# A two-half transformer sandwich on eight cores: every engine's order of work redrawn

**Profiler page.** How to read it: one execution, slowest core, us unless ns; L and a number is a source line. 1 busy time by engine, 2 the same in 40 slices (tenths; PEclk the granted TensorE clock), 3 DMA queues, 4 the chain that set the end, 5 groups by cost and what they waited for, 6 DMA issues and landing times.

```text
span 302.4 us, 4824 instructions; the slowest of 8 cores (295.8 to 302.4 us)
## 1 busy us (share of the span) xinstructions
PE 234.3 (77%) x1778; PEld 148.8 (49%) x1778; DVE 204.0 (67%) x480; ACT 171.2 (57%) x427; POOL 57.7 (19%) x56
## 2 busy tenths in 40 slices
...
DMA packets 9831, 12.12 MB, mean 40 GB/s; under 512 B 1025, under 2 KB 8266, under 8 KB 9674
## 3 DMA queue, kind: packets, MB, share of 16 engines
...
## 4 chain that ended last, share of the span: by engine, by line
DVE 34%; PE 33%; ACT 18%; issue 6%; DMA 5%; SPq 2%; POOL 0%; DVEq 0%; ACTq 0%; POOLq 0%
DVE area L1195 9%; ACT area L1628 7%; DVE neg_max L1302 4%; PE psum L793 4%; PE psum L530 4%; PE psum L736 3%; PE psum L776 3%; PE psum L827 3%; DMA staged_rows<-in_rows 3%; ACT L1430 2%; DMA query_stack<-split_scratch 2%; DVE area L1349 2%; ACT area L1637 1%; PE psum L922 1%; DVE area L1350 1%
## 5 line engine op out<-in xcount | busy, mean ns | idle before, releaser
L530 PE MATMUL psum<-cst,area 128*128 128x128 f32 x198 | 32.7, 295 | 18.6 <-DVE area L1120 6.4
L1708 POOL TENSOR_TENSOR area<-area 128x512 f32<-128x512 f32 x8 | 10.2, 1271 | 156.3 <-DVE area L1350 156.3
L530 PEld LDWEIGHTS psum<-cst,area 128*128 128x128 f32 x198 | 22.6, 147 | 29.5 <-ACT area L1628 8.0
L1575 ACT ACTIVATE area<-psum 128x1024 f32<-128x1024 f32 (+1 forms) x24 | 20.4, 880 | 16.3 <-PE psum L736 11.1
L1628 ACT ACTIVATE area<-psum,lmax,invn 128x128 f32<-128x128 f32 x64 | 28.5, 468 | 1.6 <-DVE lmax L1366 1.6
L1702 POOL TENSOR_TENSOR area<-area 128x512 f32<-128x512 f32 x16 | 21.3, 1336 | 40.5 <-DVE area L1195 19.2
L622 PE MATMUL psum<-area,cst 128*128 128x256 f32 x64 | 22.7, 492 | 7.7 <-DVE area L1203 7.7
L1302 DVE TENSOR_REDUCE neg_max<-psum 128x2 f32<-128x768 f32 (+3 forms) x22 | 23.6, 1120 | 5.5 <-PE psum L736 5.2
L1504 ACT ACTIVATE area<-area,colp 128x256 f32<-128x256 f32 x32 | 15.7, 504 | 17.7 <-DVE area L1195 15.7
L736 PE MATMUL psum<-bcst 128*128 128x128 bf16 x128 | 23.5, 281 | 0.0
L622 PEld LDWEIGHTS psum<-area,cst 128*128 128x128 f32 x64 | 14.8, 249 | 12.8 <-DVE area L1203 10.4
...
## 6 DMA issues: line engine op xcount, KB each, us to landing
wts<-in_wts SPq DMA_DIRECT2D x1, 3114.0 KB, 12.6
...
staged_ints<-in_ints SPq DMA_DIRECT2D x1, 576.0 KB, 12.3
...
```

Of the source, the lines that this page charges most:

```text
L530: ins = nc.tensor.transpose(ps[:, j * 128:(j + 1) * 128], src[:, j * 128:(j + 1) * 128], ident)
L1575: fn(head_probs(g, jk).rearrange("p i e n -> p e i n"), ps, ACT.Exp).then_inc(sem("exps"), 1)
```

**Timings so far.**

- time, median of 3 runs (lowest, highest): 304.38 us (303.0, 305.12)
- span of the profiled execution, slowest core: 302.4 us
- spans of the 8 cores: 295.8 to 302.4 us
- busy PE, PEld: 234.3, 148.8 us
- busy DVE: 204.0 us
- busy ACT: 171.2 us
- busy POOL: 57.7 us
- moved by DMA: 12.12 MB
- chain that ended last: DVE 34%, PE 33%, ACT 18%, issue 6%, DMA 5%

**Reference program.**

```python
def s6(u, xproj_w, dt_w, dt_b, A_log, D_p):
    x_dbl = u @ xproj_w.T
    dt, Bm, Cm = jnp.split(x_dbl, [DT_RANK, DT_RANK + DSTATE], axis=-1)
    dt = jax.nn.softplus(dt @ dt_w.T + dt_b)
    A = -jnp.exp(A_log)
    def step(h, inp):
        dt_t, B_t, C_t, u_t = inp
        dA = jnp.exp(dt_t[..., None] * A)
        h = dA * h + (dt_t * u_t)[..., None] * B_t[:, None, :]
        y = jnp.einsum('bdn,bn->bd', h, C_t)
        return (h, y)
    ...
def _forward(x, Wq, bq, Wk, bk, Wv, bv, Wo, bo, W_cross, shift_weights, gate):
    ...
    scores = (gt * scores_cross + (1.0 - gt) * scores_conv) * scale
    scores = jnp.where(causal[None, None], scores, -jnp.inf)
    attn = jax.nn.softmax(scores, axis=-1)
    out = jnp.einsum('bhqk,bkhd->bqhd', attn, V).reshape(b, s, H * hd)
    return out @ Wo.T + bo
    ...
def _layer(x, wqkv, qs, ksc, wo, lg, lb, w1, b1, w2, b2):
    ...
    o = local_attention(q, k, v)
    x = x + o.transpose(0, 2, 1, 3).reshape(b, n, INNER) @ wo
    ...
```

**Modification.** Each engine's string in `ORDER` is rewritten, with new PSUM banks. Half 0's units of the gated attention (`mx`, `z`, `z_in`, `u_in`, `r_in`) stand among half 1's scans. SP's fetches stand in another order: `wts_window` is the 7th of the transfers instead of the last, ahead of `colp` and `bcst`; `rows` is the second. `l_vals` has five slots instead of four and `inv_sum` four instead of two, and `lv` has other waits. `zeros` goes to the head of the list of preparation.

```diff
 def preparation():
 
-    return [("SP", "fetch", i) for i in range(len(FETCHES))] + [
+    return [("POOL", "zeros")] + [("SP", "fetch", i) for i in range(len(FETCHES))] + [
         ("PE", "dt_fold"), ("DVE", "dt_folded"), ("ACT", "decay_exp"), ("DVE", "decay"), ("DVE", "skip"), ("DVE", "bias_split"), ("SP", "bias_rows"),
-        ("POOL", "zeros"), ("DVE", "halved"), ("DVE", "bias_operands"), ("PE", "bias_products"), ("DVE", "score_bias"), ("DVE", "ffw"),
+        ("DVE", "halved"), ("DVE", "bias_operands"), ("PE", "bias_products"), ("DVE", "score_bias"), ("DVE", "ffw"),
         ("ACT", "gate_sig"), ("DVE", "mix"), ("PE", "mix_products"), ("DVE", "mixed"), ("DVE", "scales"), ("POOL", "tables"), ("PE", "shift_products"), ("DVE", "hidden_bias"), ("DVE", "scaled_w1")]
...
     "PE": """
-        2.dt_fold@0 0.xr_turn@1 1.xr_turn@2 0.bc@1 0.dt@2 1.bc@0 1.dt@3 0.c_spread.0@1 0.c_spread.1@4 0.c_spread.2@2 0.c_spread.3@5 0.c_spread.4@6
-        0.c_spread.5@7 0.b_spread.0@0 0.b_spread.1@3 0.b_spread.2@0 0.b_spread.3@3 0.b_spread.4@0 0.y_sum.0@1 0.b_spread.5@0 0.y_sum.1 0.b_spread.6@0
-        0.b_spread.7@4 0.y_sum.2 0.c_spread.6@2 0.c_spread.7@0 0.y_sum.3 1.b_spread.0@5 1.b_spread.1@3 0.v@4 0.y_sum.4 1.b_spread.2@5 1.c_spread.0@6
...
+        0.xr_turn@0 2.dt_fold@1 0.bc@2 1.xr_turn@3 0.dt@4 1.dt@3 1.bc@5 0.b_spread.7@6 0.b_spread.1@7 0.c_spread.2@0 0.b_spread.0@4 0.b_spread.2@1
+        0.c_spread.0@2 0.c_spread.3@3 0.b_spread.4@7 1.b_spread.0@5 0.b_spread.5@4 0.b_spread.3@5 0.c_spread.6@1 0.c_spread.1@5 0.y_sum.0@2
+        0.b_spread.6@7 0.c_spread.5@5 0.y_sum.1 1.c_spread.5@0 0.y_sum.2 1.b_spread.4@7 0.y_sum.3 1.c_spread.0@6 0.c_spread.4@4 1.b_spread.2@3
+        0.y_sum.4 0.y_sum.5 1.b_spread.1@5 1.b_spread.3@4 0.v@3 1.c_spread.1@1 1.v@5 0.y_sum.6 1.y_sum.0@6 1.b_spread.5@4 1.c_spread.2@7
+        0.c_spread.7@1 1.y_sum.1 1.c_spread.4@4 1.b_spread.6@1 0.y_sum.7 1.c_spread.3@7 1.b_spread.7@1 1.y_sum.2 1.c_spread.6@7 0.z_in@2 1.y_sum.3
+        0.u_in@1 1.y_sum.4 0.r_in@4 2.shift_products@1 1.y_sum.5 1.c_spread.7@2 2.bias_products@0 1.y_sum.6 1.y_sum.7 0.scores@7 1.u_in@6
...
     "DVE": """
-        0.ln_stats.0 1.ln_stats.0 2.skip 0.mean_sq 1.mean_sq 0.normed.0 0.xr 1.xr 2.dt_folded 2.decay 1.normed.0 2.bias_split 0.bc_split 0.sp_relu 0.sp_1pe
-        1.bc_split 1.sp_relu 0.sp_rest 0.dt_sum 0.dtu 1.sp_1pe 2.halved 2.bias_operands 0.scan.0 0.scan.1 0.hc.0 0.scan.2 0.scan.3 1.sp_rest 0.hc.1 1.dt_sum
-        0.scan.4 1.dtu 0.scan.5 0.hc.2 0.scan.6 0.scan.7 0.hc.3 0.scan.8 2.ffw 0.scan.9 0.hc.4 0.scan.10 0.scan.11 0.hc.5 0.scan.12 1.scan.0 0.scan.13 0.hc.6
-        1.scan.1 1.hc.0 1.scan.2 0.scan.14 0.scan.15 0.hc.7 1.scan.3 1.hc.1 1.scan.4 1.scan.5 1.hc.2 1.scan.6 1.scan.7 1.hc.3 1.scan.8 1.scan.9 1.hc.4
-        1.scan.10 1.scan.11 1.hc.5 1.scan.12 1.scan.13 1.hc.6 1.scan.14 1.scan.15 0.mx 0.v_rows 1.v_rows 1.hc.7 2.score_bias 2.mix 0.z 0.q_cols 0.r 0.k_cols
-        2.scales 2.scaled_w1 0.score_max 1.mx 2.mixed 2.hidden_bias 0.probs 1.z 1.q_cols 1.r 1.k_cols 0.hr 1.score_max 0.gated 0.ln_stats.1 1.probs
...
+        0.ln_stats.0 0.mean_sq 1.ln_stats.0 0.xr 1.mean_sq 0.normed.0 1.xr 2.decay 2.dt_folded 2.bias_split 0.bc_split 0.sp_1pe 2.skip 0.sp_relu
+        1.sp_1pe 1.sp_relu 1.bc_split 0.sp_rest 0.dt_sum 0.dtu 2.bias_operands 0.scan.1 0.scan.0 0.scan.2 0.hc.0 0.scan.3 1.sp_rest 0.hc.1 0.scan.5
+        0.scan.4 0.hc.2 2.halved 0.scan.6 0.scan.7 0.scan.9 1.dt_sum 0.hc.3 0.scan.8 1.dtu 2.ffw 0.scan.11 0.scan.10 1.normed.0 0.hc.4 0.hc.5 1.scan.0
+        1.scan.1 0.scan.12 0.scan.13 0.hc.6 0.scan.15 1.hc.0 1.scan.3 1.scan.2 0.scan.14 1.hc.1 1.scan.5 1.scan.4 0.hc.7 1.hc.2 1.scan.7 1.scan.6
+        1.hc.3 0.mx 1.scan.9 1.scan.8 1.hc.4 0.z 1.scan.10 1.scan.12 1.scan.13 1.scan.11 1.hc.5 1.hc.6 2.mix 1.scan.15 1.scan.14 1.hc.7 2.hidden_bias
+        0.q_cols 0.k_cols 2.score_bias 1.mx 0.score_max 2.scaled_w1 0.probs 0.v_rows 1.z 0.r 1.k_cols 1.q_cols 1.r 0.hr 2.mixed 1.v_rows 1.score_max
+        0.gated 0.ln_stats.1 1.probs 0.normed.1 2.scales 0.ln_stats.2 0.normed.2 1.hr 1.gated 0.fg.0 0.fg.2 0.fg.1 1.ln_stats.1 0.fh.1 0.fh.0 0.fh.2
...
     "SP": """
-        0.load 1.load 2.fetch.0 2.fetch.2 2.fetch.3 2.fetch.1 2.fetch.8 2.fetch.5 2.fetch.4 2.fetch.6 2.fetch.7 2.fetch.12 2.fetch.9 2.fetch.11 2.fetch.10
-        2.bias_rows 2.fetch.13 0.spill_keys 0.spill_queries 0.restack 1.spill_keys 1.spill_queries 1.restack 0.max_spill 0.max_stack 1.max_spill 1.max_stack
-        0.v_moved.0.0 0.v_moved.0.1 1.v_moved.0.0 1.v_moved.0.1 0.v_moved.1.0 0.v_moved.1.1 1.v_moved.1.0 1.v_moved.1.1 0.store 1.store""",
+        2.fetch.0 2.fetch.4 0.load 1.load 2.fetch.1 2.fetch.11 2.fetch.13 2.fetch.2 2.fetch.6 2.fetch.10 2.fetch.7 2.fetch.5 2.fetch.12 2.fetch.8
+        2.fetch.3 2.fetch.9 2.bias_rows 0.spill_keys 0.spill_queries 0.restack 1.spill_keys 1.spill_queries 1.restack 0.max_spill 0.max_stack
+        1.max_spill 1.max_stack 0.v_moved.0.0 0.v_moved.0.1 1.v_moved.0.0 1.v_moved.0.1 0.v_moved.1.0 0.v_moved.1.1 1.v_moved.1.0 1.v_moved.1.1
+        0.store 1.store
+    """,
 }
 
...
         l_keys = sb("l_keys", [P, DEPTH, 4, SEQ])
-        l_vals = sb("l_vals", [P, BLOCKS, INNER])
+        l_vals = sb("l_vals", [P, BLOCKS + 1, INNER])
         l_vals_moved = sb("l_vals_moved", [P, BLOCKS, INNER])
...
         nm_parts = halves("nm_parts", [P, NJ, PARTS * HEADS], BF16)
-        inv_sum = halves("inv_sum", [P, 2, NJ, 4])
+        inv_sum = halves("inv_sum", [P, GROUPS, NJ, 4])
         ssq = halves("ssq", [P, NJ, 2, LHEADS])
...
             return NJ * half[0] + j
+
+        def kept(l, b):
+
+            return BLOCKS if l and b == NJ - 1 else b
...
                         mm(ps[0:64, d], pt[:, c:c + 64], l_vals_moved[:, block(j), d], start=True, stop=True)
-                        ins = mm(ps[64:128, d], pt[:, c + 64:c + 128], l_vals[:, block(j), d], start=True, stop=True)
+                        ins = mm(ps[64:128, d], pt[:, c + 64:c + 128], l_vals[:, kept(l, block(j)), d], start=True, stop=True)
                     full(ins)
...
                     o = ready("o_turn", g)[:, 0:HALF].rearrange("p (j c d) -> p j c d", j=NJ, d=32)
-                    inv = own(inv_sum)[:, g % 2, :, :]
+                    inv = own(inv_sum)[:, g, :, :]
                     step(nc.vector.reciprocal(inv, o[:, :, :, 8]))
...
                     ps = ready("lv_in", l, j)
-                    if l and half[0] == 0 and j == NJ - 1:
-
-                        act.wait_ge(sem("v_moved00_1"), 16 * 2)
-                    fn(l_vals[:, block(j), :], ps, ACT.Copy).then_inc(sem("lv"), 1)
+                    if l:
+                        for moved in range(NJ):
+                            act.wait_ge(*landed(f"v_moved{l - 1}{moved}_", 2 if block(moved) else 1))
+                        act.wait_ge(*product("l_values", l - 1, j))
+                    fn(l_vals[:, kept(l, block(j)), :], ps, ACT.Copy).then_inc(sem("lv"), 1)
...
                     if m >= 2:
-                        pool.wait_ge(*at("scan", 2 * (m - 2) + 1))
+                        pool.wait_ge(*all_of("scan", [(2 * m - 4,), (2 * m - 3,)]))
                     tt(blocks(A(S6_DBU[m % 2], 2), HALF), blocks(A(S6_B[m % 2], 2), HALF), A(DTU).unsqueeze(1).to_broadcast([P, 2, HALF]), ALU.mult).then_inc(sem("dbu"), 1)
...
                         sp.wait_ge(*product("l_values", l - 1, j))
-                    eng.dma_start(l_vals_moved[64:128, b, :], l_vals[0:64, b, :]).then_inc(moved, 16)
+                    eng.dma_start(l_vals_moved[64:128, b, :], l_vals[0:64, kept(l, b), :]).then_inc(moved, 16)
                     if b:
                         sp.wait_ge(*(at("lv", l, j - 1) if j else of_half(0, "lv", l, NJ - 1)))
-                        eng.dma_start(l_vals_moved[0:64, b, :], l_vals[64:128, b - 1, :]).then_inc(moved, 16)
+                        eng.dma_start(l_vals_moved[0:64, b, :], l_vals[64:128, kept(l, b - 1), :]).then_inc(moved, 16)
```

More of the change, by code:

```diff
@@ L174 @@
[L174 to L177, removed]
@@ new lines @@
+        0.ax_turn@2 1.f_up.0@1 0.k_in@0 0.q_in@7 1.f_down@2 0.v_in@1 1.ax_turn@0 1.k_in@1 1.q_in@0 0.row_scores.0.0@6 0.row_scores.1.0@4
+        0.row_scores.0.1@2 0.row_scores.1.2@0 0.row_scores.1.1@6 0.row_scores.1.3@4 1.row_scores.0.3@0 0.max_turn@2 1.row_scores.1.0@6
+        1.row_scores.0.0@4 1.row_scores.0.2@2 1.row_scores.1.7@0 1.row_scores.1.6@6 1.row_scores.1.4@4 1.row_scores.0.7@2 1.row_scores.1.1@0
+        0.pair_scores.0.0@2 1.v_in@6 1.row_scores.1.2@0 1.row_scores.0.6@2 1.row_scores.0.4@6 0.pair_scores.1.0@4 1.row_scores.0.5@0
@@ new lines @@
+        0.pair_scores.0.1@6 1.row_scores.1.5@4 0.head_values.0.0@2 0.head_values.0.1 1.row_scores.1.3@6 0.pair_scores.1.1@0 0.pair_scores.2.0@2
+        1.row_scores.0.1@4 0.head_values.1.0@0 0.head_values.1.1 0.o_turn.0@1 0.pair_scores.2.1@6 0.pair_scores.3.0@2 1.max_turn@0 0.o_turn.1@4
+        0.head_values.2.0@5 0.pair_scores.3.1@6 0.head_values.2.1 0.head_values.3.0@4 0.head_values.3.1 0.o_turn.2@0 0.o_turn.3@1 0.ao_turn@7
```

(62 more changed lines are left out.)

70 lines of the change are left out of this document (6 added, 64 removed).

**Effect.** Slower: a run takes 2.3% more time than it did.

The changed kernel takes 312.14 us (median of 4 runs, 310.08 to 312.76) where the kernel before, run beside it, takes 304.75 (303.0 to 305.7). The ratio is 1.0228, with a 95% interval of 1.0145 to 1.0311: it is slower, as the whole interval lies above 1. Medians and ranges are over all runs; ratios, and times called undisturbed, leave out the runs in which one die took over 1% longer than the other at a lower clock, or which were over 1.5% above the fastest of their kernel. The profiled execution has a span of 310.8 us on its slowest core, core 4; the cores lie between 302.5 and 310.8, where they lay between 295.8 and 302.4.

What follows compares the result with a forecast made beforehand. It took the late head, with DVE too full to absorb it, to set the time: 304.4 + 8 for late scans - 4 given back = 308 us, with 8 chances in 10 for 300.5 to 315.

Steps and rivals of the forecast that it cites:

- The order of service: In the head's shared fetch queue: transfers served close to in order, so xrT, waiting for colp, starts near 19.5 us.
- bcst, the table that every spreading product reads: In the head: behind all but the 576 KB table, it lands near 28 us, putting the first scan at 31 or 32.
- The path from xrT to the first scan: In the head: 13.9 us, about 3.5 us of it preparation doable while waiting, so first scan at about 30 us.
- The delay: At the first layer's scans: they start about 8 us late.
- Nothing absorbs it: Behind the head: DVE is busy 29.45 of the 30 us from 30 to 60, so the delay stays.
- What the new order gives back: In scans and gated attention: half 0's attention runs under half 1's scans, giving 3 to 4 us.
- The extra slots: In the buffers given more slots: they bring under 1 us.
- The rival: In the head: small transfers overtake the large one, head costs 0 to 2 us, overlap gives 6; 299 us, no separate chance.
- the head's term: In the sum, for the head: 8 us added because the scans start late.

**Why the prediction was right, and where its sizes were off.**

The change made the kernel 2.3% slower (ratio 1.0228, 1.0145 to 1.0311; 312.14 us beside 304.75). The prediction said slower, 308 us, with a range of 300.5 to 315. The main cause is the one it named. The 3114 KB of weights for the windowed layers, which nothing reads until much later, were moved ahead of two small tables, colp (29 KB) and bcst (232 KB), that the first layer needs at once, on a queue that serves its transfers close to in order. So the first scan of the first layer, on which everything behind waits, starts 9 us later. With the fetch order alone put back, the changed kernel takes 303.11 us, against 305.05 for the kernel before, 1.2% less by the undisturbed runs (ratio 0.988, 0.9821 to 0.9939). With the new fetch order alone, the kernel before takes 315.29 us (1.0304). With only that one large transfer issued last again, the first scan starts at 22.0 us instead of 31.1 on the slowest cores (medians of the eight: 22.5 and 31.7). Of its four runs the two undisturbed took 300.44 and 302.64 us, beside 303.92 for the kernel before; the other two took 309.99 and 312.15.

The steps, one by one:

- The order of service: said was that colp would hold xrT (the scaled copy of the turned input, its first reader on the path) until near 19.5 us. Measured 17.9 to 18.7 on the eight cores, 1 to 1.6 us sooner. The step held. The Trainium skill states the rule in "DMA: Bandwidth & Descriptors", section "Queues, rings and completion order": on each DMA engine the descriptors are consumed in ring order. By that rule 29 KB wait out 3 MB, and the trace agrees: 14.4 us from colp's issue at 3.83 to the start of xrT at 18.27. The same section says that completion as such is not first in, first out; no run here depended on that.
- bcst, the table that every spreading product reads, was said to land near 28 us. It was first used at 23.7 to 26.6, so what was said was 1.4 to 4.3 us too late. The first scan was said to come 3 to 4 us behind it. Where bcst decides, it comes 5.9 us behind it, on four of the eight cores of the changed kernel (26.61 to 32.48, for one).
- The path from xrT to the first scan: said was 13.9 us less 3.5 us of preparation that could be done while waiting. It was 12.85 us (18.27 to 31.12), and 12.9 on the four cores where colp decides. This step failed. The 13.9 us came from a core on which DVE had also waited 2.26 us for the bias rows; on the four cores without that wait the kernel before took 12.2 us. And the preparation (`bias_operands`, four DVE steps that make tables for the score bias) reads colp, the very table that was late, so it could not move into the wait for it; in DVE's order it also stands behind the last step of the scan's input, which ended at 27.8. It ran from 27.75 to about 31.2, again just ahead of the first scan. It did fit into a wait for bcst: with colp alone ahead of the large transfer it was over by 23.3 on one core, whose first scan came at 29.78.
- The errors cancelled: xrT and bcst came sooner than said, and the paths from them were longer. The first scan was said to start at 31 or 32, and starts at 31.0 to 32.5, which is in part luck. The delay was said to be 8 us, and here a size was off. I had subtracted the start on one late core (23.77). The median of the eight cores is 22.7 before and 31.7 after, which is 8.9 us. The fetch order costs more in the times, 10.2 us in the orders of before (305.05 to 315.29) and 9.0 in the new ones (303.11 to 312.14), or 10.6 by the ratios (0.988 to 1.0228, 3.5%).
- Nothing absorbs it: this held. With the fetch order as the only difference, half 1's keys, its row maxima, the output store and the span all differ by 8.5 to 8.6 us on the slowest cores (133.80 and 125.27; 168.65 and 160.09; 305.40 and 296.86; 310.8 and 302.2). By the medians of the eight cores the first scan is 9.1 us later and the last output store 9.6.
- What the new order gives back: said was 3 to 4 us, for letting half 0 do its gated attention under half 1's scans. The new orders up to the head scores, without the new fetches, take 302.07 us beside 305.05 (ratio 0.987, 0.9752 to 0.9988), which is 4 us, with an interval from 0.4 to 7.6. The stretch from the first scan to half 1's keys falls from 105.2 to 101.8 us (medians of the eight cores). The size held as far as the runs resolve it. That it comes from half 0's gated attention under half 1's scans is not shown by itself: no run moved those units alone.
- The extra slots: said was under 1 us. They were not run alone and stay unmeasured.
- The rival, that small transfers overtake the large one and the kernel takes 299 us: refuted for these transfers by the 14.4 us above. colp landed at 18.2 us, just behind the 3114 KB at 18.1.

The sum of 304.4 + 8 - 4 came out 4 us low. By the ratios the head's term cost 10.6 us instead of 8, and all else gave back 3.7 (ratio 0.988): 304.75 + 10.6 - 3.7 makes 311.7. The term to mend is the head's. What is shown is its cause and its size. That bcst alone suffices is shown by a run: with colp alone issued ahead of the large transfer xrT is back at 9.0 us, but bcst is used only at 26.1 on the slowest core, the latest first scan stays at 32.3, and the kernel takes 311.77 us. That colp alone suffices is shown by the traces: in the kernel before with the new fetches the first scan follows xrT by 12.2 us on all eight cores, with bcst first used anywhere from 24.5 to 26.8. The reverse run, bcst ahead and colp behind, was not made.
